# Bias of the last pass by an identity product, its stores issued by ScalarE, and layer-norm work placed ahead of bank emptying

**Profile.** One profiled execution on the slowest core, in us unless ns is written; L12 is line 12 of the kernel. 1 busy time (PEld: TensorE's weight loads), 2 busy tenths in 40 slices (PEclk: granted clock), 3 DMA queues, 4 the chain that ended last, 5 costly groups with the idle time before them and its releaser, 6 DMA issues.

```text
span 1120.9 us, 25361 instructions; the slowest of 8 cores (1113.6 to 1120.9 us)
## 1 busy us (share of the span) xinstructions
PE 1084.1 (97%) x8998; PEld 761.3 (68%) x8998; DVE 517.2 (46%) x787; ACT 419.4 (37%) x748; POOL 605.2 (54%) x811
## 2 busy tenths in 40 slices
PE   5999999999999999999999999999999999999996
PEld 4444477787877777777877788788777777544442
DVE  4355366545436452423232323332255144558986
ACT  2340043545454545443333334333434343442220
POOL 3555378565657464756576755656676667001110
PEclk8999999999999999999999999999999999999998
DMA  9999834232333232322544544335522039839982
GB/s 285 325 334 291 274 45 89 77 121 97 118 119 118 84 116 100 100 63 70 169 87 63 106 142 134 104 99 171 92 79 73 6 96 253 277 125 302 322 300 116
DMA packets 59742, 166.46 MB, mean 148 GB/s; under 512 B 6882, under 2 KB 15202, under 8 KB 59106
## 3 DMA queue, kind: packets, MB, share of 16 engines
q1 hardware_dynamic: 39744, 116.93, 33.8%
q0 software_dynamic: 10224, 26.74, 10.2%
q10 hardware_dynamic: 9650, 21.15, 5.1%
HBM read 137.54 MB, written 37.75 MB: 156 GB/s over the span
## 4 chain that ended last, share of the span: by engine, by line
PE 81%; DVE 8%; issue 5%; DMA 2%; POOL 1%; ACT 1%; DVEq 0%; SPq 0%; ACTq 0%; POOLq 0%
PE PS L700 32%; PE PS L725 16%; PE PS L714 15%; PE PS L672 5%; PE PS L659 4%; PE PS L926 3%; PE PS L894 2%; DVE RT L1397 2%; PE PS L819 1%; PE PS L810 1%; DVE SMF L1186 1%; PE PS L758 1%; DMA XTP<-WqkT 1%; DVE AB L1405 1%; DVE X L1400 1%
## 5 line engine op out<-in xcount | busy, mean ns | idle before, releaser
L700 PE MATMUL PS<-XNF,AB 128*128 128x256 bf16 x3584 | 429.1, 273 | 0.1
L700 PEld LDWEIGHTS PS<-XNF,AB 128*128 128x128 bf16 x3584 | 351.2, 98 | 89.2 <-issue 1.2
L571 POOL TENSOR_TENSOR RS<-RS 128x256 bf16<-128x256 bf16 x224 | 219.0, 978 | 299.9 <-ACT RS L1045 299.1
L1037 ACT ACTIVATE RT<-PS 128x512 f32<-128x512 f32 x224 | 134.0, 598 | 408.5 <-PE PS L700 403.3
L725 PE MATMUL PS<-AB,RS 128*128 128x512 bf16 x896 | 266.5, 379 | 0.0
L714 PE MATMUL PS<-AB,RS 128*128 128x256 bf16 x1568 | 244.8, 272 | 3.3 <-POOL RS L573 2.2
L714 PEld LDWEIGHTS PS<-AB,RS 128*128 128x128 bf16 x1568 | 143.9, 97 | 39.8 <-issue 5.5
L573 POOL TENSOR_TENSOR RS<-RS 128x256 bf16<-128x256 bf16 x224 | 169.0, 755 | 0.0
L1275 DVE SCALAR_TENSOR_TENSOR CNT<-YS,CNT 128x1024 bf16<-128x1024 f32 x120 | 160.3, 1336 | 5.2
L1045 ACT ACTIVATE RS<-RT 128x512 bf16<-128x512 f32 x224 | 141.2, 630 | 20.7
L572 POOL TENSOR_TENSOR RS<-RS 128x128 bf16<-128x128 bf16 x224 | 129.4, 578 | 0.0
(11 more groups left out here) (151 smaller groups left out, 831.1 us busy)
## 6 DMA issues: line engine op xcount, KB each, us to landing
AB<-Wfc SPq DMA_DIRECT2D x32, 512.0 KB, 11.3
AB<-x SPq DMA_DIRECT2D x32, 512.0 KB, 12.8
out<-AB POOLq DMA_DIRECT2D x31, 512.0 KB, 8.1
X<-x SPq DMA_DIRECT2D x28, 512.0 KB, 4.0
AB<-Wproj SPq DMA_DIRECT2D x26, 512.0 KB, 11.5
XTP<-xtm_scratch SPq DMA_DIRECT2D x44, 256.0 KB, 3.1
XTP<-xn_scratch SPq DMA_DIRECT2D x18, 512.0 KB, 3.6
AB<-xn_scratch SPq DMA_DIRECT2D x16, 512.0 KB, 15.9
```

Source lines behind the costliest of these rows:

```text
L571: po.tensor_tensor(g[:, 128:384], h[:, 0:256], h[:, 256:512], ALU.add).then_inc(sem["cmb"], 1)
L700: ins = pe.matmul(hbk(("h", n))[:, half * 256:(half + 1) * 256], fc_cols(2 * (n % 16) + half, c), xnf(b)[:, c * 256:(c + 1) * 256], start= ...
L1037: ac.activation(RB, hbk(("h", n)), AF.Relu).then_inc(sem["ha"], 1)
```

**Timings so far.**

- time, median of 3 runs: 1122.55 us (1122.06 to 1123.26)
- profiled execution: 1122.5 us, span 1120.9 us on the slowest core (1113.6 to 1120.9 us)
- TensorE busy: 1084.1 us (97%)
- VectorE busy: 517.2 us (46%), in the last four slices of forty 8, 9, 8 and 6 tenths
- ScalarE busy: 419.4 us (37%)
- GpSimd busy: 605.2 us (54%)
- chain that ended last: PE 81%, DVE 8%, issue 5%, DMA 2%

**Computes.**

```python
# x: [8, 4096, 1024]
xn = layernorm(x)
mixed_q, mixed_k = xn @ Wq + bq, xn @ Wk + bk
q_w = softmax((mixed_q @ Wqa + bqa) / 8, axis=1)      # over the 4096 rows, 16 heads
pooled_q = einsum('bsh,bshd->bhd', q_w, mixed_q)      # one row per sequence
mixed_qk = mixed_k * pooled_q
k_w = softmax((mixed_qk @ Wka + bka) / 8, axis=1)
pooled_k = einsum('bsh,bshd->bhd', k_w, mixed_qk)
s = (pooled_k * mixed_q) @ Wt + bt + mixed_q
h = square(relu(xn @ W_fc.T)); y = h @ W_proj.T
# five steps: mem = 0.9*mem + y - (mem > 1); count the steps with mem > 1
g = silu(count / 5)
out = x + s * g
```

**Modification.** The bias of the last pass is the product of the 128 x 128 identity with the bias row in all 128 rows, instead of a row of ones with one row; the last two tiles take it too. The first half tile of the last pass comes after all units. ScalarE issues the stores of the last pass, which GpSimd did. Roots come ahead of the emptying of side banks (ScalarE), norms ahead of the block sums and the spike steps (VectorE), and row maxima one position earlier.

```diff
         def by_pe(t):
-            return t % 3 == 1
+            return t % 3 == 1 or t >= NT - 2
...
-            def out_store(t):
-                po.wait_ge(sem["fadd"], t + 1)
-                po.dma_start(out_d[t * 128:(t + 1) * 128, :], final_x(t)).then_inc(sem[f"so{t % NXF}"], 16)
...
-            for t in range(NT - 1):
-                out_store(t)
-            for i in range(NXF):
-                po.wait_ge(sem[f"so{i}"], 16 * (1 if i == NXF - 1 else 2))
...
                 if by_pe(t):
-                    pe.matmul(FB[k % 4][:], ONES[0:1, :], CROW[:, nh * 512:(nh + 1) * 512], start=True, stop=False)
+                    pe.matmul(FB[k % 4][:], I128[:], SCB[:, nh * 512:(nh + 1) * 512], start=True, stop=False)
...
                 m_unit(u)
-                if u == 12:
-                    final(0)
-            for k in range(1, 2 * NT):
+            for k in range(2 * NT):
                 final(k)
...
-                ac.copy(CROW, CB[0:1, :]).then_inc(sem["crow"], 1)
+                ac.copy(SCB, CB).then_inc(sem["crow"], 1)
+
+            def out_store(t):
+                ac.wait_ge(sem["fadd"], t + 1)
+                ac.dma_start(out_d[t * 128:(t + 1) * 128, :], final_x(t)).then_inc(sem[f"so{t % NXF}"], 16)
...
                 relu(n)
                 square(n)
+                if n - 1 in STATS_AT:
+                    rstd(STATS_AT[n - 1])
                 for kind, m, cp in sides(n):
...
                     acc_copy(b - 1)
-                if n - 1 in STATS_AT:
-                    rstd(STATS_AT[n - 1])
...
             for t in range(4, NT):
+                out_store(t - 4)
                 silu(t)
+            for t in range(NT - 4, NT - 1):
+                out_store(t)
+            for i in range(NXF):
+                ac.wait_ge(sem[f"so{i}"], 16 * (1 if i == NXF - 1 else 2))
...
                     side_out(key)
+                if n in NORM_AT:
+                    ln_norm(NORM_AT[n])
                 if b > 2 and p == 0:
                     for i in range(7):
                         acc_add(b - 1, i)
...
                     ln_stats(STATS_AT[n])
-                if n in NORM_AT:
-                    ln_norm(NORM_AT[n])
...
-                if n == SQ:
+                if n == SQ - 1:
                     soft_rowmax("q")
-                if n == SK:
+                if n == SK - 1:
                     soft_rowmax("k")
```

More of the change, by code:

```diff
@@ L252, in build_nc @@
         T1 = RT[:, 1024:1280]
-        CROW = SCB[0:1, :]
         HBANK = (PS[4], PS[7])
```

**Predicted.** TensorE was taken to bound the kernel nearly everywhere, with VectorE becoming the limit in the last pass. Gains of 4.1 + 1.2 + 0.8 + 1.4 = 7.5 us took 1122.55 to 1115.0 us, range 1112.0 to 1118.0.

**After the run.** The edit saved 1.2% of the run time.

| | before | after |
|---|---|---|
| time, median | 1122.48 us | 1108.89 us (1107.81 to 1111.99) |
| ratio to before | 1 | 0.9883, interval 0.9862 to 0.9903 |
| profiled execution | 1122.5 us, span 1120.9 us | 1111.99 us, span 1110.4 us (the other seven cores 1101.9 to 1106.5 us) |

A forecast was written before the change was run, and what follows sets the result against it.

The forecast's parts named there:

- the end after the last sum stays: End of the kernel, behind VectorE's last sum: moving the stores from GpSimd to ScalarE leaves this stretch unchanged, no gain counted.
- VectorE, too, needs 11.21 us and follows without a rest: Last pass, three tiles: VectorE needs as long as TensorE, so it becomes the limit and TensorE only runs ahead.
- the forecast of 2 to 4: Last pass: identity products at 0.22 us instead of one-row ones at 0.33 give TensorE 2 to 4 us; little counted.
- put ahead of them, they should be done in time: Block boundaries, positions 16 and 64: two norms ahead of the block sums, with their roots, end TensorE's waits, 4.1 us less.
- one position earlier takes away 1.2 us: TensorE's wait for VectorE's row maximum: moving the maximum one position earlier removes all 1.2 us.
- The 0.8 us wait for the last emptied bank: End of the matrix product: the last pass's first half tile, moved behind its units, fills TensorE's 0.8 us wait.
- The 1.4 us for tile 30: Last pass: VectorE loses tile 30's two sums of 0.69 us, a gain of 1.4 us.
- The way to a slower kernel,: Roots waiting for VectorE's statistics hold a bank 0.4 us for 24 tiles, 9.6 us, so 1124.7 us; chance of slower 0.04.

**Why the kernel came out faster than predicted.**

The kernel fell from 1122.48 to 1108.89 us, 13.6 us, and 7.5 us had been forecast. Three causes of similar size carry it, each shown by a kernel that took this part alone back, on a chip where before takes 1124.98 us and the changed kernel, by its ratio of 0.9883, about 1111.8 us. With all stores back on GpSimd the time was 0.9921 of before (4.3 us more than the changed kernel's), with the one-row bias product back 0.9911 (3.2 us), with roots and norms back in their old places 0.9916 (3.7 us). These ratios are known to about 0.002 either way, so the times alone hardly part the kernels; what shows each cause is that, in its kernel, the stretch of the trace that it bears on (the end, the last pass, the waits for a norm) grew on all eight cores.

**The stores: the step "the end after the last sum stays" failed, and it was the largest miss.** The end was put at no gain; the stretch from VectorE's last sum to the end of the span fell from 7.8 to 2.8 us, and with all stores back on GpSimd it was 7.3 us. GpSimd closes with a DRAIN that takes 5.85 us and can start only when it has seen its last store land; before, that was behind everything else, at 1114.87 us of a span of 1120.9 us. With the stores on ScalarE it runs at 956 us, unseen. Because the kernel with only the last seven stores on ScalarE, and 24 still on GpSimd, is as fast as the changed one (0.9886 of before), it is the place of the DRAIN in time and not the stores' path. The page's table of costs shows no trace of it, since a DRAIN isn't busy time; the 4.9 us at the end, in which neither an engine nor a transfer works, were there to be seen in the profile of before. The Trainium skill, page "VectorE: DVE Perf Modes", section "The DRAIN you can't avoid", speaks of DRAINs of about 12 ns on all engines at a program's ends; GpSimd's took 4.98 to 5.85 us in these traces, so the measurement decides.

**The identity: the step "VectorE, too, needs 11.21 us and follows without a rest" failed.** TensorE's pace for three tiles went from 11.21 to 10.79 us, 0.21 us for each of two products, and 24 products make 5.0 us, above the forecast of 2 to 4. That forecast put the one-row product at 0.33 us, since it took the 8.58 us of 39 products as their pace; that figure ends with the last product's whole 0.38 us. From start to start a product takes 10.79 / 50 = 0.216 us, so 48 take 10.36 us and a one-row product 0.43 us. Little of the gain was counted, as VectorE seemed full. It needs 10.98 us: in the 11.21 us before, the second of the two products with the gate, in a tile whose bias TensorE adds, waited for TensorE: with the one-row product it starts, in nearly every such tile, 0.18 us behind the modelled end of TensorE's half tile. Now the two run back to back. The chain's rows of such a pair, before and, below, after (start us, us, what):

```profile
1098.73 0.64 DVE X L1393
1099.37 0.05 issue
1099.49 0.70 DVE X L1393
```

```profile
1084.19 1.29 DVE X L1391 x2
```

With the one-row product back, TensorE takes 11.21 us again, the chain runs through it, and VectorE's last sum stands 150.6 us behind the first unit of the matrix product instead of 146.8. So the equal pace of two engines was read as two limits; it was one limit and one follower.

The cause of the one-row product's price stands in the rows of the weight loads. Before (the line's weight loads, and for how long their engine sat idle ahead of them: us, times), then after, from 990 us on, on the slowest core (busy us, mean ns, idle us before them):

```profile
L924 PEld LDWEIGHTS PS<-SC,ONES x22: 90/91/93, 992.9 to 1108.3; 1*128 1x128 bf16 x22
...
  issue: 9.7, 22
```

```profile
L917 PEld LDWEIGHTS PS<-AB 128*128 128x128 bf16 x506 | 49.5, 98 | 59.7
...
L915 PEld LDWEIGHTS PS<-SC,I 128*128 128x128 bf16 x24 | 2.3, 98 | 2.8
```

A one-row load stands 9.7 / 22 = 0.44 us behind the load before it, an identity load 2.8 / 24 = 0.12 us, as the other loads do (59.7 / 506 = 0.12). So it isn't hidden behind the product before it. That the number of rows is the reason is the reading of these rows; no run varied it. The Trainium skill, page "TensorE: Matmul & The Clock Gate", section "Why this matters for your kernels", says that a product with 32 rows takes a full one's time. In this stream the one-row product took twice that, 0.43 against 0.22 us.

**The norms: the sum was nearly right (4.1 us forecast, 3.7 us by the kernel with them put back), but by luck, not for the reason given.** Two waits of TensorE for a norm were to vanish, as the norms were put ahead of the block sums. The step "put ahead of them, they should be done in time" failed for the larger part: each of the two waits shrank from 2.04 to 1.31 us only, 1.5 us in all. Of the two norms of a pair, the first stands at the block boundary and got ahead of the block sums; the second comes one position later and still stands behind them (on core 0 the first norm at 201.97 us, the sums from 207.29, the second norm at 210.28 us). What made up for it was not in the sum: behind 11 of the 16 waits of 2.04 us in the trace of before the granted clock fell to 0.5 for about 3.4 us, and behind none of the waits of 1.31 us. This is the lower of the two levels, 1.2 instead of 2.4 GHz. The Trainium skill, page "TensorE: Matmul & The Clock Gate", section "Part 1: The HAM clock gate", names these two states for an idle and a busy array, and the trace agrees. A fall costs 1.6 to 1.8 us: before, cores with little other waiting took 808.9 us for the positions without a fall, 810.6 with one and 812.1 with two; with the norms back, cores with one fall and no other wait took 810.6 us, against 807.3 in the changed kernel, and 1.5 us of these 3.3 are the waits themselves.

**The row maximum: the step "one position earlier takes away 1.2 us" failed whole.** TensorE's wait for it is 1.2 us as before. At the earlier position the maximum stands behind the same seven block sums, with nothing of VectorE's in between, so it starts right behind the last of them in both kernels (on core 2 at 502.81 us behind a sum at 502.20, now 496.63 behind 496.03).

**The first half tile and tile 30.** The 0.8 us wait for the last emptied bank, which the first half tile of the last pass was to fill, is gone, as forecast. The 1.4 us for tile 30, whose bias sums VectorE lost, hardly show: with the one-row product kept, but these two parts of the change in, VectorE's last sum stood 150.6 us behind the first unit against 151.5 before, 0.8 us for both where 2.2 had been counted, since TensorE, then the limit, took on two products of 0.43 us. Neither was tried alone.

**The way to a slower kernel,** roots that hold back the emptying of banks for 0.4 us in each of 24 tiles, didn't happen: no wait of TensorE for ScalarE shows in the positions, and no run shows the 0.4 us.

**What to carry to other kernels.**

Two engines that take the same time for a repeated piece of work need not both be at their limit: look in the faster stretch of each for the gaps of tens of nanoseconds, and sum its operations start to start where nothing holds them, before one is called full. Read the last microseconds of a span by stretch: time with no work and no transfer belonged to a closing instruction here, and the engine that has it should be given its last task early. When work is moved ahead of a wait, follow each instance to its new neighbours; a pair of which one half moves left most of the wait here.

**What was not expected of the hardware.**

- GpSimd's closing DRAIN took 4.98 to 5.85 us (4.98 to 5.00 with nothing sent since long, 5.28 and 5.85 behind its own stores). What it does inside, no run shows.
- A wait of TensorE of 2.04 us was followed by half its clock in 21 of 32 cases (before, and with the norms back), one of 1.31 us in none of 64.
- A one-row weight load stood 0.44 us behind the load before it, a 128-row one 0.12 us.
